# A new order of small work items in a fused attention and mixture-of-experts kernel

### What is the reference?

```python
q_lat = q @ q2l_w.T + q2l_b            # 16 heads, latent 32
k_lat = k @ kv2l_w.T + kv2l_b
q_lat = q_lat * cos + _rotate_half(q_lat) * sin
k_lat = k_lat * cos + _rotate_half(k_lat) * sin
q_for_k = q_lat @ wqk_w.T + wqk_b
att = jnp.einsum('bhql,bhkl->bhqk', q_for_k, k_lat) * L ** (-0.5)
att = softmax(where(causal, att, -inf))
y = einsum(att, v_lat) @ l2o_w.T + l2o_b
x = _layernorm(x + (y @ cproj_w.T + cproj_b))
gates = softmax(x @ gate_w)             # top 2 of 8, then the experts
```

### Which lines change?

The bias of the residual is added in four parts of two token blocks each, at places 14.75, 17, 19.25 and 21.5 instead of one piece at 10.75. The scatters of a batch go from a steady pace of 3.5 places to groups of four, six and six at the pace 1.5, in the last six places of three units. The copy and the subtraction of the second key half (KH, KL) stand 1.5 places later. The split of x into a high and a low part is done in halves of 512 columns, and its load gets places of its own (XL). The load of the latent weights stands 3.5 places sooner.

```diff
 PLACES = {
-    "LAT": (-53.5, 0), "Uq": (-50.25, 0.875), "SWAPq": (-49.25, 0), "ROPEq": (-45, 0), "WQ": (-41.5, 1.625),
+    "LAT": (-57, 0), "Uq": (-50.25, 0.875), "SWAPq": (-49.25, 0), "ROPEq": (-45, 0), "WQ": (-41.5, 1.625),
     "QL": (-41, 1.125), "STACKq": (-32.25, 0.875), "Uk": (-43.75, 0.625), "SWAPk": (-43, 0), "ROPEk": (-37.25, 0.5),
-    "KH": (-34.75, 1.75), "KL": (-33.75, 1.875), "STACKk": (-29.75, 6.375), "S": (-27.75, 22.375), "MT": (-4.5, 0),
+    "KH": (-34.75, 3.25), "KL": (-33.75, 3.375), "STACKk": (-29.75, 6.375), "S": (-27.75, 22.375), "MT": (-4.5, 0),
     "MD": (-3.25, 0), "PV": (5.25, 2), "OE": (11.5, 15.625), "PACK": (24.75, 0), "RCP": (28.75, 0), "INV": (31.25, 0),
-    "Y": (36.5, 0), "X": (-60.75, 2.5), "V": (-23.5, 1.5), "RES": (4.5, 0), "ZB": (10.75, 0), "C": (39.5, 1),
+    "Y": (36.5, 0), "XL": (-63, 3.5), "X": (-61, 4.5), "V": (-23.5, 1.5), "RES": (4.5, 0), "ZB": (14.75, 2.25), "C": (39.5, 1),
     "NORM": (43.5, 0), "NX": (49.25, 0.75), "ZT": (53.5, 1.5), "G": (54.5, 1.5), "STORE": (68.25, 0),
-    "R": (66.5, 0.375), "CNT": (72.25, 0.375), "SCAT": (77, 3.5)}
+    "R": (66.5, 0.375), "CNT": (72.25, 0.375), "SCAT": (87.25, 1.5)}
...
             if g == 0 and b:
-                put("X", *[("X", b, kc) for kc in range(KC)])
+                put("XL", *[("XL", b, kc) for kc in range(KC)])
+                first, pace = PLACES["X"]
+                at += [(first + pace * kc + 1.25 * half, ("X", b, kc, half)) for kc in range(KC) for half in range(2)]
...
-                put("ZB", ("ZB", b))
+                put("ZB", *[("ZB", b, i) for i in range(ZB_PARTS)])
...
-                put("SCAT", *[("SCAT", b, k, tb) for k in range(2) for tb in range(TB)])
+                first, pace = PLACES["SCAT"]
+                scatters = [("SCAT", b, k, tb) for k in range(2) for tb in range(TB)]
+                at += [(first + 24 * (i // 6) + pace * (i % 6), it) for i, it in enumerate(scatters, 2)]
...
                 if kind == "X":
-                    kc = it[2]
-                    done = KC * (n - 1) + kc + 1
-                    dve.wait_ge(x_loaded, 16 * done)
-                    if kc == 0:
-                        dve.wait_ge(u_ready[1], 2 * GROUPS * n)
-                    nc.vector.tensor_copy(x_hi[:, kc, :], x_raw[:]).then_inc(x_hi_ready, 1)
-                    dve.wait_ge(x_hi_ready, done)
-                    nc.vector.tensor_tensor(x_lo[:, kc, :], x_raw[:], x_hi[:, kc, :].bitcast(F32),
+                    kc, half = it[2:]
+                    cols = slice(HALF * half, HALF * half + HALF)
+                    if half == 0:
+                        dve.wait_ge(x_loaded, 16 * (KC * (n - 1) + kc + 1))
+                        if kc == 0:
+                            dve.wait_ge(u_ready[1], 2 * GROUPS * n)
+                    nc.vector.tensor_copy(x_hi[:, kc, cols], x_raw[:, cols]).then_inc(x_hi_ready, 1)
+                    dve.wait_ge(x_hi_ready, 2 * (KC * (n - 1) + kc) + half + 1)
+                    nc.vector.tensor_tensor(x_lo[:, kc, cols], x_raw[:, cols], x_hi[:, kc, cols].bitcast(F32),
                                             ALU.subtract).then_inc(x_lo_ready, 1)
...
                 elif kind == "ZB":
-                    pool.wait_ge(res_loaded, 16 * n + 16)
-                    nc.gpsimd.tensor_tensor(z[:], z[:], wts["z_bias"][:].unsqueeze(1).to_broadcast([P, TB, C]),
+                    tbs = TB // ZB_PARTS
+                    part = z[:, tbs * it[2]:tbs * it[2] + tbs, :]
+                    if it[2] == 0:
+                        pool.wait_ge(res_loaded, 16 * n + 16)
+                    nc.gpsimd.tensor_tensor(part, part, wts["z_bias"][:].unsqueeze(1).to_broadcast([P, tbs, C]),
                                             ALU.add).then_inc(z_biased, 1)
```

More of the change, by code:

```diff
@@ L320, in is_late @@
                     or it[0] in ("C", "NORM", "NX", "ZT", "G", "STORE", "R", "CNT", "SCAT") and it[1] == B - 1)
-        R_STEPS, R_CHOSEN, R_COUNTED = 22, 12, 15
+        R_STEPS, R_CHOSEN, R_COUNTED, ZB_PARTS = 22, 12, 15, 4
         items = [it for _, it in sorted((p for n in range(UNITS) for p in unit_items(n)), key=lambda p: p[0])]
@@ L359, in sync_items @@
                     sp.dma_start(lat_w[:].bitcast(F32), lat_dram[n % GROUPS]).then_inc(lat_loaded, 16)
-                elif kind == "X":
+                elif kind == "XL":
                     kc = it[2]
-                    if 2 * n + kc > KC:
-                        sp.wait_ge(x_lo_ready, 2 * n + kc - KC)
+                    if KC * n + kc > KC:
+                        sp.wait_ge(x_lo_ready, 2 * (KC * n + kc - KC))
                     sp.dma_start(x_raw[:], dram["xT"][n, P * kc:P * kc + P, :]).then_inc(x_loaded, 16)
@@ L455, in tensor_items @@
                     if it[2] == 0 and n:
-                        pe.wait_ge(x_lo_ready, KC * n)
+                        pe.wait_ge(x_lo_ready, 2 * KC * n)
                     for j in range(2):
@@ L468, in tensor_items @@
                         if n >= GROUPS:
-                            pe.wait_ge(x_lo_ready, KC * (n // GROUPS))
+                            pe.wait_ge(x_lo_ready, 2 * KC * (n // GROUPS))
                         pe.wait_ge(lat_loaded, 16 * n + 16)
@@ L713, in vector_items @@
                     if tb == 0:
-                        dve.wait_ge(z_biased, n + 1)
+                        dve.wait_ge(z_biased, ZB_PARTS * n + ZB_PARTS)
                     nc.vector.tensor_tensor(z[:, tb, :], src[:, 0:C], z[:, tb, :], ALU.add).then_inc(z_ready, 1)
```

### What does the profiler show before the change?

How to read it: one execution, slowest core, us unless ns; L and a number is a source line. 1 busy time by engine, 2 the same in 40 slices (tenths; PEclk the granted TensorE clock), 3 DMA queues, 4 the chain that set the end, 5 groups by cost and what they waited for, 6 DMA issues and landing times. The chain is left out here.

```text
span 2344.3 us, 43530 instructions
## 1 busy us (share of the span) xinstructions
PE 2101.9 (90%) x12268; PEld 1469.4 (63%) x12268; DVE 1723.0 (73%) x4995; ACT 1367.7 (58%) x3316; POOL 1310.6 (56%) x1478
## 2 busy tenths in 40 slices
PE   3898998999899999899999999983499999999698
PEld 2654664565555555566556555642399999999587
DVE  3676686687677668668667767836488888888498
ACT  1265655555555565565565556563288778878354
POOL 2355564665754674666465476453577777777000
PEclk7799999999998899999899899995699999999899
DMA  6556556556555555655654556515122222222575
GB/s 181 120 136 141 122 111 161 117 118 155 121 117 134 127 124 120 151 121 112 153 123 110 133 124 145 115 39 212 26 76 74 75 76 74 74 75 68 178 244 169
DMA packets 190406, 284.46 MB, mean 121 GB/s; under 512 B 54072, under 2 KB 111056, under 8 KB 190032
## 3 DMA queue, kind: packets, MB, share of 16 engines
q1 hardware_dynamic: 168608, 236.43, 42.4%
q0 software_dynamic: 17152, 35.81, 5.0%
q10 hardware_dynamic: 4416, 9.44, 1.1%
HBM read 100.03 MB, written 37.90 MB: 59 GB/s over the span
## 5 line engine op out<-in xcount | busy, mean ns | idle before, releaser
L544 ACT ACTIVATE probs<-scores_T 128x512 f32<-128x512 f32 (+3 forms) x1536 | 654.5, 492 | 246.8 <-PE scores_T L433 236.0
L783 POOL TENSOR_SCALAR_AFFINE_SELECT probs<-probs 128x256 f32<-128x256 f32 x512 | 206.2, 411 | 526.0 <-ACT probs L544 523.1
L492 PE MATMUL ring<-k_stack,q_stack_b 96*128 96x512 f32 (+3 forms) x1024 | 399.3, 432 | 21.7 <-DVE neg_part L691 9.1
L691 DVE TENSOR_REDUCE neg_part<-ring 128x1 f32<-128x512 f32 x512 | 333.6, 684 | 97.6 <-PE ring L492 94.2
L433 PE MATMUL scores_T<-q_stack_b,k_stack 98*128 98x512 f32 (+3 forms) x1024 | 321.2, 390 | 43.6 <-ACT probs L544 42.4
L450 PE MATMUL o_ps<-probs,v_ones 128*17 128x512 f32 (+3 forms) x3072 | 343.6, 521 | 1.8 <-POOL probs L783 1.6
L492 PEld LDWEIGHTS ring<-k_stack,q_stack_b 96*128 96x128 f32 x1024 | 194.5, 199 | 229.0 <-issue 72.8
L696 DVE CUSTOM_DVE_ANT_0 ring<-ring,mask 128x384 f32<-128x384 f32 (+3 forms) x512 | 243.5, 508 | 113.0 <-PE ring L492 110.8
L696 DVE CUSTOM_DVE_ANT_0 ring<-ring,mask,neg_part 128x384 f32<-128x384 f32 (+3 forms) x512 | 260.6, 555 | 68.8 <-PE ring L492 68.3
L1107 ACT ACTIVATE o_sb<-ht_ps,ln_b,ln_g 128x128 f32<-128x128 f32 x544 | 217.9, 450 | 85.0 <-PE ht_ps L1056 84.4
L433 PEld LDWEIGHTS scores_T<-q_stack_b,k_stack 98*128 98x128 f32 x1024 | 188.3, 200 | 98.4 <-ACT probs L544 76.6
(11 more groups left out here) (190 smaller groups left out, 4555.1 us busy)
## 6 DMA issues: line engine op xcount, KB each, us to landing
u_rot<-u SPq DMA_DIRECT2D x128, 256.0 KB, 3.7
k_stack<-u_rot SPq DMA_DIRECT2D x128, 256.0 KB
lat_w<-lat_split SPq DMA_DIRECT2D x32, 512.0 KB
q_stack_a<-u_rot SPq DMA_DIRECT2D x64, 256.0 KB
q_stack_b<-u_rot SPq DMA_DIRECT2D x64, 256.0 KB
k_stack<-u SPq DMA_DIRECT2D x64, 256.0 KB
y<-y_rows SPq DMA_DIRECT2D x32, 512.0 KB, 6.6
x_raw<-in_xT SPq DMA_DIRECT2D x16, 512.0 KB, 6.1
```

The source lines that it names most:

```text
L492: nc.tensor.matmul(out[:, 0:k1 - k0], q_stack[qb // 4][0:3 * L, row_buf(n, qb // 4), h, P * (qb % 4):P * (qb % 4) + P], k_stack[0:3 * L, n ...
L544: nc.scalar.activation(probs[:, s % 2, h, cols], sc[(t + j) % 3][:, HALF - w:HALF], ACT.Exp).then_inc(exp_done, 1)
L691: nc.vector.tensor_reduce(neg_part[:, n % 2, part_col], src[:], AX_X, ALU.max, negate=True).then_inc(max_taken, 1)
L783: nc.gpsimd.affine_select(both, both, [[0, 2], [1, P]], ALU.is_ge, zero, base=0, channel_multiplier=-1).then_inc(kept, 1)
```

### How long did it take before?

| | |
|---|---|
| median of 3 runs | 2360.26 us (2353.28 to 2370.83) |
| the profiled execution | 2346.0 us, span 2344.3 us |
| granted TensorE clock, mean | 0.935 |
| TensorE matmul busy | 2101.9 us (90%) |
| VectorE busy | 1723.0 us (73%) |
| ScalarE busy | 1367.7 us (58%) |
| GpSimd busy | 1310.6 us (56%) |

### Did it help?

New time over old: 1.0208, so slower.

The changed kernel takes 2410.93 us (median of 10 runs, 2400.57 to 2417.14), the kernel before, timed with it, 2360.14 us (2343.57 to 2386.54). The ratio is 1.0208, with a 95% interval of 1.0171 to 1.0245: the change costs some 50 us.

A forecast was written before the change was run, and what follows sets the result against it. TensorE was taken to set the pace in the attention units, losing time to idle bursts and a lowered clock. Savings 44 + 5 + 24 + 2 less 5 made 70 us, from 2360 to 2290 us, range 2235 to 2350 us.

The forecast's parts named there:

- the earlier latent weights are worth 2 us: Attention units: loading the latent weights sooner was forecast to save 2 us.
- scatters and add parts meet the masks: 5 us together: Second halves of units: scatters and add parts meet diagonal masks, six scatters follow the last unit; 5 us cost together.
- the strongest way to the other side: Two units per batch: masks held back 2 us delay probability products, clock falls, 2390 us; slower by over 1%: 0.06.
- the add behind the rope removes 70% of the 63 us in the third unit's stretches, 44 us, and 5 us elsewhere: Seven 24 us stretches behind the old add: 33.6 us idle plus 29.8 clock shortfall; 44 us saved, 5 at an eighth stall.
- the x split in halves and the later key half give 24 us: Seven stretches around the x split: 24 us idle and 37 us clock shortfall; 40%, or 24 us, saved.
- part of the price of a stall: Attention stretches: TensorE's stalls cost idle time plus granted-clock shortfall, 33.6 and 29.8 us behind the old add.

### Why was the prediction wrong?

Forecast were 2290 us and a range of 2235 to 2350 us; 2410.93 us were measured, beside 2360.14 for the kernel before. A unit below is the work for four heads of one batch; a batch has four units, and each engine takes its items from one list in order.

**The main cause.** Two of the five moves cost the time. With the load of the latent weights and the scatters put back in their places, and all else as changed, the kernel took 2354.79 us, 0.9966 of the kernel before. The earlier load alone, in the kernel before, made it 1.0119 times as long, and the grouped scatters alone 1.0177 times. Their losses cover one another: the whole change stands at 1.0208, and with only the scatters put back it still stands at 1.0197. The load of 512 KB now runs ahead of the copies of q and k in one queue and fills the pause that the DMA engines had ahead of the k copies, so the score products of the next unit start some 2 us later behind an unchanged issue of the k copies. The last group of scatters stands in the same half unit as GpSimd's wait for the layer norm's moments, so three scatters of about 1 us come ahead of late masks, and TensorE waits 3.8 us for them in six batches. TensorE's granted clock falls behind both waits, and the clock's shortfall grew by 60 us beside 64 us more of span.

**The step "the earlier latent weights are worth 2 us" failed, in its sign.** It looked only at who would get the weights sooner. No wait of TensorE for them stood in the trace of before but one of 8.3 us at the start, and the changed kernel still has one of 8.1. What the load passes in the queue was not asked. It costs about 28 us alone (0.0119 x 2363).

**The step "scatters and add parts meet the masks: 5 us together" failed in size.** The mechanism, scatters and parts of the residual add holding back the diagonal masks, was named, also as the strongest way to the other side, at 2390 us; but the place was taken wrongly. I counted 2 us of scatter and add part ahead of a mask, in two units of every batch. It was the first unit of a batch, where GpSimd had stood still for 8.9 us at the layer norm's step, and no add part is there. The scatters alone cost about 42 us (0.0177 x 2366), not 5. In the seven first units of that run's profile TensorE was idle 29.7 us instead of 8.8, six waits of 3.8 us among them, and the clock's shortfall was 17.5 us instead of 0.0.

**The step "the add behind the rope removes 70% of the 63 us in the third unit's stretches, 44 us, and 5 us elsewhere" failed.** With load and scatters put back and the add still behind the rope, the third units of the second to the eighth batch had 36.6 us of idle time and 26.8 us of clock shortfall, against 38.4 and 25.5 before: nothing was removed. The add of 4.58 us did stand ahead of the key side's rope, but two things of the path were wrong. The first is what TensorE waited for. The prediction said that the key stack comes late; the trace of before has this instead, TensorE first and ScalarE below:

```profile
789.21 0.80 PE L433 MATMUL scores_T<-q_stack_b,k_stack 98*128 98x512 f32 x1 [5.26 <-ACT probs L544]
```

```profile
788.04 0.63 ACT L563 ACTIVATE u_rot<-u 128x512 fp32r<-128x512 f32 x1 [5.93 <-POOL u L768]
```

ScalarE stood at its copy of the key for a rope step (the position rotation) of GpSimd, the exp behind that copy came late, and TensorE stood at the transposed scores. The second is what else held the rope. GpSimd's next item between the rope steps was the multiplication by the inverse sums, whose transfer lands late; the add had covered part of that wait, and so had the scatters. With the add gone, GpSimd waited there 4.5 us by itself, 42.1 us in all instead of 6.5, in the kernel with load and scatters put back. When that multiplication was moved behind the rope too, the stall of the transposed scores did shrink (31.5 to 11.8 us), and TensorE waited for the key stack instead (26.1 to 46.7 us): the kernel took 2370.37 us, 1.0046 of before. Idle time and clock shortfall of a stretch are thus no sum that a fix of its first cause pays out. The 63 us were also read from stretches at even distances of 191.7 us, and not right behind each add, where it is 70 us.

**The step "the x split in halves and the later key half give 24 us" was too large.** The three remaining parts together (with the add in parts) gained 0.34% (0.08 to 0.60), about 8 us, where 73 us were forecast for them. In the seven second units, where x is split, idle time and clock shortfall together fell from 56.1 to 47.2 us, 16% and not 40%. The wait that the halves were to shorten did shrink, but it was small: TensorE's waits at the router's products for a ring buffer that VectorE empties, in the kernel before and with load and scatters put back:

```profile
PE ring L517 <- DVE neg_part L691: 10.2, 6, 2.1
```

```profile
PE ring L519 <- DVE neg_part L694: 5.0, 6, 0.9
```

In the same profiles the second unit went from 51.3 to 50.1 us, and the fourth from 40.1 to 41.3. How the gain divides among the three parts was not tried, and that the x split gains by itself is not shown.

**What held.** The clock was rightly taken as part of the price of a stall, and it is most of this result too: its mean fell from 0.935 to 0.912, a shortfall of 212 us instead of 152, beside 64 us more of span. The new stalls were paid in that coin.

### What carries over to other kernels?

Before an item is moved in an in-order queue, look at what it passes, not only at what it waits for or serves: a transfer of 512 KB that nobody waits for still delays the urgent ones issued behind it, where the queue has no pause left to take it. Before short items are gathered in a "free" half, look for a blocking wait there, since all that is queued behind it is released at once and in order. When a stall is found behind a long instruction, read the next items on that engine and the next gates of the stalled one: if they open just as late, taking the instruction away moves the wait and saves nothing.

### What did the runs show of the hardware?

The two waits of TensorE whose stretches are shown, of 3.77 and 2.74 us, were each followed by a whole stretch of 4 us at a granted clock of 0.50, and 1.00 was back some 10 us and some 6 us behind their ends. What a stall costs in clock differs much from one to the next. In the kernel before, waits of 5.4 and 5.3 us at the same place of two batches ended at 408.75 and 789.21 us. Behind the first the clock was 1.00 again after 4 us, behind the second it was still 0.50 after 12 us.

The span times the mean clock is nearly the same in seven of the eight profiled executions: 2344.3 x 0.935 = 2192 us before, 2408.7 x 0.912 = 2197 changed, 2353.5 x 0.930 = 2189 with both back, 2389.9 x 0.917 = 2192 with only the load moved, 2384.4 x 0.918 = 2189 with only the scatters moved, 2372.3 x 0.925 = 2194 for the change with the load back and 2363.4 x 0.929 = 2196 with the inverse sums' product behind the rope. The eighth, the change with the scatters back, has 2398.2 x 0.923 = 2214: 32 of its 54 us above the kernel before are clock shortfall. In the others the order of the work set how long the clock was low, and with it nearly all of the differences. Within one kernel it holds to under 1%: among the runs of the kernel before timed in the last comparison the quickest had 2338.0 us at 0.940 and the longest 2372.6 us at 0.919, products of 2198 and 2180.
